# One fused image-and-text block on one core: decay factors of the text scans in PSUM, scans over pairs of sequences, text statistics in batches, weight rounding on POOL

## The chip, the cores and the metric

The kernel runs on one core of one Trainium2 chip, in one launch. The metric is the device time of a run in microseconds. Unless a line says otherwise, times in the text are counted from the start of the profiled span.

## The reference, cut to what matters

The input is 32 images and 32 texts of 128 tokens; the width is 256. Images become 16 tokens each, and image and text tokens form one sequence of 144. Then an RWKV attention with a layernorm ahead of it, then a gated feed-forward with a layernorm ahead of it, whose weights are quantised to 4 bits in blocks of 32 and whose activations are quantised to 16 bits with one scale for the whole tensor.

```python
h = concatenate([patches(x) @ W.T + b + pos, txt], axis=1)            # (32, 144, 256)
xm = mix of layernorm(h) and layernorm(h) one token earlier
k, v, r = exp(min(xm @ Wk.T, 60)), xm @ Wv.T, xm @ Wr.T
S = scan along the tokens: S[t] = decay * S[t-1] + y[t]               # y = k * v, and y = k
h = h + (sigmoid(r) * wkv / wk) @ Wo.T                                # wk, wkv from S and first
x = act_qdq(layernorm(h))                                             # one max over everything
up, gate = act_qdq(x @ dq(w_up).T), act_qdq(x @ dq(w_gate).T)
h = h + act_qdq(act_qdq(gate * sigmoid(gate)) * up) @ dq(w_down).T
dq(w): s = max|block of 32| / 7;  clip(round(block / s), -8, 7) * s
```

## The kernel before, in words

The program is written by hand for the five engines, with a semaphore for every handover, so each engine's order is the order in the source. PE multiplies and transposes, ACT evacuates PSUM and computes exp and tanh, DVE holds the scans, the reciprocals and the statistics, POOL the elementwise products, SP the DMA queue.

**Attention loop.** It has NV = 18 steps v. Step v handles one half of the channels (v % 2) of one group: v = 0 and 1 all the image tokens, and v = 2 to 17 four texts each. In one step DVE (lines 1124 to 1140) does, in this order: `negated_means` (L1033, waits for POOL's power L353), `s3d` (seed copy L1052, scan of the denominators L1058, 128x516, one instruction for four texts), `s4b` (maximum, L1093), `moments_of` (bn_stats L1022, bn_aggr L1025, variance L1028; rows of the second layernorm for chunk v - 3, and rows of one chunk of text for the first layernorm as long as there are any), `s3n` (seed copy L1071, product L1074, scan of the numerators L1080), `s3r` (reciprocal, L1089). POOL does, in one step: `quotient(v-1)` (L392), `denominator(v)` (L376), `numerator(v)` (L383, L386), `clamp(v+1)` (L369), the power (L353), `mix(v+3)` (L362, L365). The scan's first operand is `decay_txt`, a row of decay factors in SBUF with zeros at the seed columns; the second is `ke` or `kv`, in SBUF too.

PE computes three projections per step (L466), transposes (L459, L508) and the output projection `wo` (L496, L498) into two alternating banks, `O_BANK = (6, 7)`. ACT's order is in lines 780 to 811.

**Ahead of the loop** DVE takes the block maxima of the weights `w_gate` and `w_up` (`weight_steps`, L973 to L976), their overall maxima by way of a PE transpose and a matmul with ones (L529, L532), the text statistics of chunks 0 to 5, the image statistics out of PSUM, and rounds `w_gate` (`weight_values(0)`, L996 to L1003). `w_up` is rounded inside the loop (`weight_integers(1)` at v = 12, `weight_products(1)` at v = 14), and the maxima of `w_down` are taken at v = 16.

**Behind the loop** come the last four second-layernorm chunks, the maximum over all of x (L1158, then PE transpose L588, L1176, seven warm-up matmuls L515, matmul with ones L591, L1178), and the quantisation of x: ACT makes 16-bit integers (L820), DVE splits them into two fp16 parts (`x_parts`, L1187 and L1189). Then PE runs the gate product (L571), nine tiles of 6 x 6 matmuls. DVE, behind the first two `x_parts`, rounds `w_down` (L989 to L1003), then makes for every tile one `x_parts` and four maxima (L1203, L1208). Up product, sigmoid, down product and output follow; the change does not touch them.

```python
            for v in range(NV):
                if v >= 1:
                    negated_means(v + 2)
                s3d(v)
                if v >= 5:
                    s4b(v - 5)
                moments_of(v)
                s3n(v)
```

## Time and profile before

| what | value |
|---|---|
| median of 3 runs | 576.98 us (576.87 to 579.86) |
| the profiled execution | 577.01 us, span 575.2 us |
| mean granted TensorE clock | 0.932 |
| PE, DVE, ACT, POOL busy | 85%, 81%, 58%, 28% of the span |
| start, up to the first scan | 0 to 45.3 us |
| attention loop | 45.3 to 244.6 us |
| tail of the loop and scale of x | 244.6 to 272.4 us |
| gate product | 272.4 to 345.5 us |
| sigmoid, up and the products | 345.5 to 499.7 us |
| down product and output | 499.7 to 575.2 us |

A row of the timeline gives the start, the duration, the engine, the line, what it writes and reads, and in brackets the idle time of the engine just before it with what ended that time. A row of the groups gives engine, line, shape and count, then busy time and the mean of one in ns. The cuts between stages are the start of the first scan (L1058), of the last reciprocal (L1089), of the first gate matmul (L571), the last gate maximum, and the first down matmul (L647).

### The profile page before, as it was taken

The page shows a single profiled execution, that of the slowest core. Times are in us where ns is not written, and L with a number is a line of the kernel's source. Part 1 is how long each engine was busy: PE and PEld are TensorE (multiplying, and loading weights), DVE is VectorE, ACT ScalarE, POOL GpSimd, SP SyncE. Part 2 cuts the span into 40 slices and gives each one's busy share as a digit, 9 for nine tenths or more (in the row PEclk, how much of TensorE's full clock was granted, in tenths as well). Part 3 has the DMA queues.
Part 4 walks back from the last instruction along what each step waited for, and adds up shares of the span by engine and source line. Part 5 has one row for each costly group of instructions (what it writes and reads, how often), then busy time and mean ns, then how long its engine had stood idle before and what let it go on. Part 6 is the DMA issues. An engine that isn't in the chain of part 4 may idle for free.

```text
span 575.2 us, 7138 instructions
## 1 busy us (share of the span) xinstructions
PE 489.3 (85%) x2305; PEld 290.0 (50%) x2305; DVE 464.2 (81%) x633; ACT 334.2 (58%) x440; POOL 163.4 (28%) x158
## 2 busy tenths in 40 slices
PE   8538698879888779564999998999999899599997
PEld 6414364446445445353444454344444344488886
DVE  2657798899899999954999989999988998755553
ACT  2056556647656554334555549999869977534340
POOL 0156668876886787440000000000000000000000
PEclk9959878989899898867999999999999899799999
DMA  8800000000000000000000000000000000134343
GB/s 340 360 0 1 1 18 20 37 18 20 36 19 19 19 36 20 18 36 18 2 0 0 0 0 2 0 0 0 1 0 1 0 0 0 37 111 146 125 130 109
DMA packets 11871, 24.46 MB, mean 43 GB/s; under 512 B 1221, under 2 KB 5957, under 8 KB 11466
## 3 DMA queue, kind: packets, MB, share of 16 engines
q1 hardware_dynamic: 11552, 24.12, 11.4%
q8 instruction: 9, 0.15, 0.1%
q10 hardware_dynamic: 298, 0.09, 0.1%
q14 instruction: 12, 0.10, 0.1%
HBM read 14.77 MB, written 9.44 MB: 42 GB/s over the span
## 4 chain that ended last, share of the span: by engine, by line
PE 39%; DVE 36%; POOL 10%; issue 7%; ACT 6%; DMA 1%; POOLq 0%; ACTq 0%; DVEq 0%
PE PSUM L571 20%; PE PSUM L647 12%; DVE WORK L1058 6%; DVE gmax L1236 5%; DVE BIG L1246 5%; DVE st L1022 4%; DVE WORK L1080 4%; POOL BIG L383 3%; POOL rs L353 2%; PE PSUM L440 2%; DVE WORK L1074 2%; POOL WORK L369 2%; POOL BIG L386 1%; ACT WORK L915 1%; DVE xmax L1093 1%
## 5 line engine op out<-in xcount | busy, mean ns | idle before, releaser
L571 PE MATMUL PSUM<-XQ,WT 128*128 (+1 forms) x936 | 206.6, 383 | 11.0 <-ACT WORK L919 4.6
L571 PEld LDWEIGHTS PSUM<-XQ,WT 128*128 128x128 f16 x936 | 91.7, 99 | 125.1 <-issue 11.9
L466 PE MATMUL PSUM<-BIG 128*128 128x512 f32 x216 | 107.5, 634 | 21.4 <-POOL BIG L365 21.4
L466 PEld LDWEIGHTS PSUM<-BIG 128*128 128x128 f32 x216 | 41.3, 201 | 63.6 <-issue 39.2
L647 PE MATMUL PSUM<-WT,XQ 128*128 128x256 f16 x648 | 71.5, 274 | 0.0
L647 PEld LDWEIGHTS PSUM<-WT,XQ 128*128 128x128 f16 x648 | 63.6, 98 | 7.9 <-issue 0.2
L419 POOL PARTITION_ALL_REDUCE tot<-amax x3 | 1.1, 357 | 227.5 <-DVE amax L1158 227.5
L1089 DVE RECIPROCAL BIG<-BIG 128x512 f32<-128x512 f32 x18 | 60.0, 3332 | 0.1
L496 PE MATMUL PSUM<-BIG 128*128 128x256 f32 x144 | 44.6, 439 | 15.9 <-POOL BIG L392 15.9
L829 ACT COPY BIG<-PSUM 128x512 f32 (+1 forms) x54 | 31.5, 584 | 34.5 <-PE PSUM L571 34.5
L944 ACT ACTIVATE WORK<-BIG,sc 128x1536 int16 (+1 forms) x17 | 26.7, 1574 | 33.6 <-DVE XQ L1347 33.6
L496 PEld LDWEIGHTS PSUM<-BIG 128*128 128x128 f32 x144 | 31.2, 229 | 24.1 <-POOL BIG L392 12.6
L1058 DVE TENSOR_TENSOR_SCAN WORK<-BIG,WORK 128x516 f32<-128x516 f32 (+1 forms) x18 | 34.7, 1927 | 8.4 <-POOL WORK L369 7.8
L1355 DVE SCALAR_TENSOR_TENSOR WORK<-PSUM,sc,XQ 128x512 f32<-128x512 f32 x18 | 13.5, 750 | 32.8 <-PE PSUM L647 32.8
L1305 DVE TENSOR_TENSOR BIG<-WORK 128x1536 f32<-128x1536 int16 (+2 forms) x22 | 32.2, 1462 | 6.6 <-ACT WORK L919 6.5
L392 POOL TENSOR_TENSOR BIG<-BIG 128x512 f32<-128x512 f32 x18 | 36.0, 1998 | 4.7 <-DVE BIG L1089 4.7
L383 POOL TENSOR_TENSOR BIG<-BIG,WORK 128x512 f32<-128x512 f32 x18 | 24.0, 1332 | 43.5 <-DVE WORK L1080 37.8
L725 ACT ACTIVATE WORK<-PSUM 128x512 f32<-128x512 f32 x18 | 10.8, 599 | 40.2 <-PE PSUM L466 39.0
L1203 DVE TENSOR_REDUCE gmax<-BIG (+2 forms) x20 | 31.6, 1586 | 2.8 <-ACT BIG L829 2.8
L353 POOL TENSOR_TENSOR rs<-ve,mhalf 128x2 f32<-128x2 f32 (+2 forms) x24 | 22.1, 920 | 41.3 <-DVE ve L1028 41.1
L915 ACT ACTIVATE WORK<-BIG,sc 128x1536 int16 (+2 forms) x22 | 29.4, 1336 | 6.3 <-DVE sc L1171 4.3
L753 ACT ACTIVATE BIG<-WORK,first 128x512 f32<-128x512 f32 x18 | 13.0, 720 | 33.6 <-DVE WORK L1074 33.5
(135 smaller groups left out, 788.0 us busy)
## 6 DMA issues: line engine op xcount, KB each, us to landing
h_scratch<-WORK SPq DMA_DIRECT2D x18, 256.0 KB, 2.0
XQ<-h_scratch SPq DMA_DIRECT2D x18, 256.0 KB, 2.6
out<-WORK SPq DMA_DIRECT2D x16, 256.0 KB, 2.2
XQ<-in_txt SPq DMA_DIRECT2D x1, 2560.0 KB, 20.7
BIG<-in_tokx SPq DMA_DIRECT2D x3, 768.0 KB, 6.7
BIG<-in_proj SPq DMA_DIRECT2D x1, 1024.0 KB, 13.1
XQ<-in_txt SPq DMA_DIRECT2D x1, 1024.0 KB, 15.0
BIG<-in_wg SPq DMA_DIRECT2D x1, 768.0 KB, 9.6
```

The costliest lines, as they stand in the source:

```text
L353: nc.gpsimd.tensor_tensor(rs[k][:, a:b], ve[k][:, a:b], mhalf[:, 0:b - a], ALU.pow).then_inc(S["rs"], 1)
L383: nc.gpsimd.tensor_tensor(plain(r, v), plain(r, v), shifted(Pn[v % 2], v), ALU.add).then_inc(S["wkv"], 1)
L392: nc.gpsimd.tensor_tensor(r, r, z[v % 2], ALU.mult).then_inc(S["rw"], 1)
L466: last = nc.tensor.matmul(PSUM[:, bank, :], projT[n][:, ih, oh * P:(oh + 1) * P], x[ih], start=(ih == 0), stop=(ih == CH - 1))
L496: nc.tensor.matmul(PSUM[:, bank, s * C:(s + 1) * C], r, projT[3][:, ih, :], start=(ih == 0), stop=False)
L571: last = nc.tensor.matmul(PSUM[:, m, :], wT[a][:, ih, m * P:(m + 1) * P], xq[:, bass.ds(j, 1), 2 * b:2 * b + 2, ih, :].rearrange("p j r t ...
L647: last = nc.tensor.matmul(PSUM[:, p, s * C:(s + 1) * C], op[p][b][:, m, s * P:(s + 1) * P], wdT[a][:, m, :], start=(m == 0 and k == 0), st ...
L915: nc.scalar.activation(g2q[p][:, 0:(b - a) * FT], gate(j, a, b), ACT.Copy, scale=col("g2_factor")).then_inc(S["g2q_ready"], 1)
L1058: nc.vector.tensor_tensor_scan(Pd[v % 2][:, 0:width], row[v % CH], k[:, 0:width], 0.0, ALU.mult, ALU.add).then_inc(S["pd"], 1)
L1089: nc.vector.reciprocal(z[v % 2], z[v % 2]).then_inc(S["rec"], 1)
L1203: nc.vector.tensor_reduce(gmax[:, 0, bass.ds(n, 1)], gate(j, a, b), AX.X, ALU.max, apply_absolute_value=True).then_inc(S["g_max"], 1)
L1305: nc.vector.tensor_tensor(gate(j, a, b), g2q[p][:, 0:(b - a) * FT], uq[p][:, 0:(b - a) * FT], ALU.mult).then_inc(S["o_ready"], 1)
```

## The change

- **Scans.** `decay_txt` moves to PSUM (bank 7, 256 columns for each half of the channels, a zero in the middle). A text scan becomes two instructions over 256 elements, one for each pair of sequences, with the seed as initial value; ahead of them a copy writes the first column of the totals (2 elements).
- **Statistics.** The chunks 6 to 11 of the text are done ahead of the loop, 12 to 15 in the steps v = 0 to 3; the power and the negated means of a batch are one instruction. The second layernorm's negated means move from the head of the step to behind `s4b` of the next step.
- **Weights.** The rounding passes go to POOL, in fp32: product with the reciprocals, add and subtract 1.5 x 2^23, clip, product with the scales; each over 128x1536. `w_gate` ahead of the loop, `w_up` and `w_down` behind POOL's last power of the loop. DVE keeps the block maxima (now at start, v = 13 and v = 15) and the units, which for `w_up` and `w_down` come out of the maximum over x (one transpose and one matmul of three columns).
- **Banks.** One output bank: `wo(c)` waits for the evacuation of c - 1; the last chunk uses the transposes' bank. The second image transpose uses the other transposes' bank.
- **Order.** `w_up` is loaded behind the texts; one of the three early `prep` jobs moves from v = 0, 1 to v = 2, 3; `a4(NV-3)` goes ahead of `a4h(NV-2)` on ACT; six warm-up matmuls behind the matmul for x instead of seven ahead of it, and twelve new ones ahead of the first projection; POOL runs one all-reduce of no use to load its code.

```diff
+        DECAY = PSUM[:, DECAY_BANK, :]
+        decay_txt = [DECAY[:, h * 2 * NTXT:(h + 1) * 2 * NTXT] for h in range(CH)]
...
             sp.dma_start(raw_ffn[0], wg).then_inc(S["ffn_in0"], 16)
             load_txt(0)
-            sp.dma_start(raw_ffn[1], wu).then_inc(S["ffn_in1"], 16)
             sp.dma_start(proj_all, proj).then_inc(S["attn_in"], 16)
             load_txt(1)
             load_txt(2)
+            sp.dma_start(raw_ffn[1], wu).then_inc(S["ffn_in1"], 16)
...
+            def weight_integers(n):
+
+                wb, wi = blocks(n)
+                pool.wait_ge(S["wloc"], n + 1)
+                if n:
+                    pool.wait_ge(S["wdeq"], n)
+                nc.gpsimd.tensor_tensor(wi, wb, by_block(brec, n), ALU.mult).then_inc(S["wratio"], 1)
+                pool.wait_ge(S["wratio"], n + 1)
+                nc.gpsimd.tensor_scalar(wint, wint, MAGIC, -MAGIC, ALU.add, ALU.add).then_inc(S["wround"], 1)
+                pool.wait_ge(S["wround"], n + 1)
+                nc.gpsimd.tensor_scalar(wint, wint, WMAX, -WMAX - 1.0, ALU.min, ALU.max).then_inc(S["wint"], 1)
+
+            def weight_products(n):
+                wb, wi = blocks(n)
+                pool.wait_ge(S["wint"], n + 1)
+                pool.wait_ge(S["wscale"], n + 1)
+                nc.gpsimd.tensor_tensor(wb, wi, by_block(bmax, n), ALU.mult).then_inc(S["wdeq"], 1)
...
+            weight_integers(0)
+            rsqrt_txt(0)
+            rsqrt(1, 0, PX, ("ve_img", "rs_img"), 1)
+            weight_products(0)
+            rsqrt_txt(1)
             for v in range(-3, NV):
...
-                if v >= 0:
-                    rsqrt(3 + v)
+                if v >= 3:
+                    rsqrt_out(v - 3)
                 if v + 3 < NV:
                     mix(v + 3)
+                if v == -1:
+                    rsqrt_txt(2)
+                if v == 3:
+                    rsqrt_txt(3)
             quotient(NV - 1)
             for c in range(NV - 3, NALL):
-                rsqrt(c + 6)
+                rsqrt_out(c)
+            for n in range(1, 3):
+                weight_integers(n)
+                weight_products(n)
...
+            def scan(totals, terms, v, kind, s_out):
...
+                nc.vector.tensor_copy(segments(totals, v)[:, 0:GSEQ:2, 0], seeds[:, kind, h, of_group(v)][:, 0:GSEQ:2])
+                for at in range(0, GSEQ // 2 * PAIRW, PAIRW):
+                    ins = nc.vector.tensor_tensor_scan(totals[:, at + 1:at + 1 + 2 * NTXT], decay_txt[h], terms[:, at + 1:at + 1 + 2 * NTXT],
+                                                       terms[:, at:at + 1], ALU.mult, ALU.add)
+                ins.then_inc(s_out, 1)
...
             for v in range(NV):
-                if v >= 1:
-                    negated_means(v + 2)
                 s3d(v)
                 if v >= 5:
                     s4b(v - 5)
-                moments_of(v)
+                if v >= 4:
+                    s4n(v - 4)
+                if v >= 3:
+                    s4a(v - 3)
+                if v == 0:
+                    text_means(2)
+                if LN1_BATCHES[3][0] + v < NCH:
+                    text(LN1_BATCHES[3][0] + v, LN1_BATCHES[3][0] + v + 1)
...
                 s3n(v)
...
-                if v == NV - 6:
-                    weight_integers(1)
-                if v == NV - 4:
-                    weight_products(1)
-                if v == NV - 2:
+                if v == NV - 5:
+                    weight_steps(1)
+                if v == NV - 3:
                     weight_steps(2)
                 s3r(v)
...
             dve.wait_ge(S["x2_max"], NALL)
+            nc.vector.tensor_copy(amax[:, 1:3], wloc[:, 1:3]).then_inc(S["wloc"], 1)
+            dve.wait_ge(S["wloc"], 4)
...
+            nc.vector.tensor_scalar(xdiag[:], ident[0:3, 0:3], xtop[:], None, ALU.mult).then_inc(S["xdiag"], 1)
             dve.wait_ge(S["xall"], 1)
...
-            weight_units(2)
-            weight_values(2)
+            weight_unit(1, PSUM[:, O_BANK, P + 1:P + 2])
+            weight_unit(2, PSUM[:, O_BANK, P + 2:P + 3])
```

## Rows read from the trace of the kernel before

**Rows 1.** Busy time by stretch (PE, PEld, DVE, ACT, POOL, clock): loop, gate product.
```profile
45.30:244.60 199.30, 161.67 (x526) 95.42 (x524) 180.60 (x266) 112.95 (x206) 145.68 (x135) 0.92 0.06 20
272.40:345.50 73.10, 73.09 (x339) 33.65 (x340) 68.40 (x61) 38.91 (x62) 0.00 (x0) 0.98 0.00 0
```
**Rows 2.** Timeline of DVE, between the reciprocals of steps 13 and 14.
```profile
203.22 0.16 DVE L1033 SCALAR_TENSOR_TENSOR nm<-mv,rs 128x2 f32<-128x2 f32 x1 [0.72 <-POOL rs L353]
...
203.50 2.19 DVE L1058 TENSOR_TENSOR_SCAN WORK<-BIG,WORK 128x516 f32<-128x516 f32 x1
...
207.24 0.68 DVE L1028 TENSOR_SCALAR ve<-mv 128x2 f32<-128x2 f32 x1
```
**Rows 3.** Groups by shape: scan of the numerators, bn_stats from SBUF and PSUM, power.
```profile
L1080 DVE TENSOR_TENSOR_SCAN WORK<-BIG,WORK 128x516 f32<-128x516 f32 x16 | 19.7, 1232 | 0.5
...
L1022 DVE BATCH_NORM_STATS2 st<-XQ 128x6 f32<-128x256 f32 x32 | 11.4, 407 | 0.1
...
L353 POOL TENSOR_TENSOR rs<-ve,mhalf 128x4 f32<-128x4 f32 x9 | 9.2, 1023 | 26.7 <-DVE ve L1028 26.7
...
L1022 DVE BATCH_NORM_STATS2 st<-PSUM 128x6 f32<-128x256 f32 x4 | 1.4, 416 | 0.0
```
**Rows 4.** Timeline of POOL, over the same stretch.
```profile
201.90 0.61 POOL L369 TENSOR_SCALAR WORK<-WORK 128x512 f32<-128x512 f32 x1
...
203.42 1.18 POOL L365 TENSOR_TENSOR BIG<-BIG 128x512 f32<-128x512 f32 x1
204.55 2.20 POOL L392 TENSOR_TENSOR BIG<-BIG 128x512 f32<-128x512 f32 x1
```
**Rows 5.** Timeline of all engines: instructions of DVE that meet one of POOL.
```profile
64.14 1.26 POOL L386 TENSOR_TENSOR BIG<-BIG 128x512 f32<-128x512 f32 x1
64.53 1.89 DVE L1013 TENSOR_TENSOR WT<-PSUM,WT 128x512 f16<-128x512 f32 x3 [3.33 <-ACT WT L680]
...
72.07 1.18 DVE L1071 COPY WORK<-BIG 128x4 f32<-128x4 f32 x1
...
226.01 1.23 DVE L1033 SCALAR_TENSOR_TENSOR nm<-mv,rs 128x2 f32<-128x2 f32 x1 [0.72 <-POOL rs L353]
```
**Rows 6.** Timeline of the start: first maximum, image statistics, first normalisation.
```profile
22.20 0.48 DVE L980 TENSOR_REDUCE wmax<-PSUM 1x1 f32<-1x128 f32 x2 [4.63 <-PE PSUM L529]
...
26.12 1.42 DVE L1022 BATCH_NORM_STATS2 st<-PSUM 128x6 f32<-128x256 f32 x4
...
29.57 1.93 ACT L686 ACTIVATE WORK<-PSUM,nm,rs 128x256 f32<-128x256 f32 x4 [20.94 <-DVE nm L1033]
```
**Rows 7.** Busy time by stretch, columns as in rows 1: first projections, first gate matmuls.
```profile
40.30:43.90 3.60, 3.60 (x6) 1.56 (x7) 0.00 (x0) 0.00 (x0) 0.00 (x0) 0.54 0.00 0
...
272.40:275.40 3.00, 2.99 (x8) 1.04 (x9) 2.86 (x6) 0.14 (x1) 0.00 (x0) 0.50 0.02 5
```
**Rows 8.** Timeline of DVE: the reciprocals of steps 4, 10, 11 and 17.
```profile
96.91 3.33 DVE L1089 RECIPROCAL BIG<-BIG 128x512 f32<-128x512 f32 x1
...
164.53 3.33 DVE L1089 RECIPROCAL BIG<-BIG 128x512 f32<-128x512 f32 x1
...
175.25 3.33 DVE L1089 RECIPROCAL BIG<-BIG 128x512 f32<-128x512 f32 x1
...
244.62 3.33 DVE L1089 RECIPROCAL BIG<-BIG 128x512 f32<-128x512 f32 x1
```
**Rows 9.** Timeline of DVE: block maxima of a weight in step 16, up to its reciprocal.
```profile
232.29 1.73 DVE L973 TENSOR_REDUCE bmax<-WT 128x48 f32<-128x1536 f32 x1
...
235.71 3.35 DVE L1089 RECIPROCAL BIG<-BIG 128x512 f32<-128x512 f32 x1
```
**Rows 10.** Timeline of the tail: ACT's first integers of x.
```profile
269.93 2.19 ACT L820 ACTIVATE WORK<-XQ,sc 128x1024 int16<-128x1024 f32 x2 [3.19 <-DVE sc L1179]
```
**Rows 11.** Timeline of DVE in the gate product: end of the third split of x.
```profile
279.82 0.69 DVE L1189 TENSOR_TENSOR XQ<-WORK,XQ 128x1024 int16 x1 [0.16 <-DVE XQ L1187]
```
**Rows 12.** Waits, all engines: DVE's gate maxima (total us, times, longest).
```profile
DVE gmax L1203 <- ACT BIG L829: 2.8, 4, 1.4
```

More of the change, by code:

```diff
@@ L87, in fused_block @@
         decay_img = [cut("BIG", SEGW) for _ in range(CH)]
-        decay_txt = [cut("BIG", TXTW) for _ in range(CH)]
         parts = [WT[:, k * HID:(k + 1) * HID].bitcast(F16) for k in range(6)]
@@ L458, in t1 @@
                     at = s * C + v % CH * P
-                    last = nc.tensor.transpose(PSUM[:, T_BANK, k * P:(k + 1) * P], xn[c % 4][:, at:at + P], ident[:])
+                    last = nc.tensor.transpose(PSUM[:, t_bank(v), k * P:(k + 1) * P], xn[c % 4][:, at:at + P], ident[:])
                 last.then_inc(S["t1"], 1)
@@ L526, in _ @@
             pe.wait_ge(S["ones"], 1)
-            for n in range(2):
-                pe.wait_ge(S["wloc"], n + 1)
-                nc.tensor.transpose(PSUM[0:1, O_BANK[n], 0:P], wloc[:, n:n + 1], ident[:]).then_inc(S["wrow"], 1)
-            for n in range(2):
-                pe.wait_ge(S["wmax"], n + 1)
-                nc.tensor.matmul(PSUM[:, O_BANK[n], P:P + 1], ones[:], wmax[:, n:n + 1], start=True, stop=True
-                                 ).then_inc(S["wall"], 1)
+            pe.wait_ge(S["wloc"], 1)
+            nc.tensor.transpose(PSUM[0:1, O_BANK, 0:P], wloc[:, 0:1], ident[:]).then_inc(S["wrow"], 1)
+            pe.wait_ge(S["wmax"], 1)
+            nc.tensor.matmul(PSUM[:, O_BANK, P:P + 1], ones[0:1, :], wmax[:], start=True, stop=True).then_inc(S["wall"], 1)
             for v in range(-3, NV):
                 if v == -1:
+                    pe.wait_ge(S["wscale"], 1)
+                    warm_up(WARM[1])
                     pe.wait_ge(S["img_h"], PX)
@@ L587, in _ @@
             pe.wait_ge(S["loc"], 1)
-            nc.tensor.transpose(PSUM[0:1, O_BANK[0], 0:P], amax[:, 0:1], ident[:]).then_inc(S["xrow"], 1)
-            warm_up(WARM[1])
-            pe.wait_ge(S["xtop"], 1)
-            nc.tensor.matmul(PSUM[:, O_BANK[0], P:P + 1], ones[:], xtop[:], start=True, stop=True).then_inc(S["xall"], 1)
+            nc.tensor.transpose(PSUM[0:3, O_BANK, 0:P], amax[:, 0:3], ident[:]).then_inc(S["xrow"], 1)
+            pe.wait_ge(S["xdiag"], 1)
+            nc.tensor.matmul(PSUM[:, O_BANK, P:P + 3], ones[:], xdiag[:], start=True, stop=True).then_inc(S["xall"], 1)
+            warm_up(WARM[2], ident, DECAY_BANK)
             pe.wait_ge(S["xq_ready"], NALL)
@@ L761, in a4h @@
                     act.wait_ge(S[f"h2_out{c % 4}"], 16 * (c // 4))
-                nc.scalar.copy(h2[c % 4], PSUM[:, O_BANK[c % 2], :]).then_inc(S["h2_ready"], 1)
+                nc.scalar.copy(h2[c % 4], PSUM[:, o_bank(c), :]).then_inc(S["h2_ready"], 1)
             def a4(c):
@@ new lines, in spread, with variance, negated_means @@
+                dve.wait_ge(s_st, taken[names])
+                for s in range(len(rows)):
+                    nc.vector.bn_aggr(mv[k][:, a + s, :], st[k][:, a + s, :]).then_inc(s_mv, 1)
+                dve.wait_ge(s_mv, taken[names])
+            def variance(k, a, b, done):
+                nc.vector.tensor_scalar(ve[k][:, a:b], mv[k][:, a:b, 1], LN_EPS, None, ALU.add).then_inc(S[done], 1)
+            def negated_means(k, a, b, made, done, count):
+                dve.wait_ge(S[made], count)
+                nc.vector.scalar_tensor_tensor(nm[k][:, a:b], mv[k][:, a:b, 0], -1.0, rs[k][:, a:b], ALU.mult, ALU.mult
+                                               ).then_inc(S[done], 1)
@@ L1054, in s3d @@
                 dve.wait_ge(S["ke_min"], v + 1)
+                if v == 0:
+                    dve.wait_ge(S["wdeq"], 1)
                 if v >= 2:
                     dve.wait_ge(S["den"], v - 1)
-                row, width = (decay_img, SEGW) if image(v) else (decay_txt, TXTW)
-                nc.vector.tensor_tensor_scan(Pd[v % 2][:, 0:width], row[v % CH], k[:, 0:width], 0.0, ALU.mult, ALU.add
-                                             ).then_inc(S["pd"], 1)
+                scan(Pd[v % 2], k, v, 0, S["pd"])
                 if image(v):
@@ L1078, in s3n @@
                     dve.wait_ge(S["wkv"], v - 1)
-                row, width = (decay_img, SEGW) if image(v) else (decay_txt, TXTW)
-                nc.vector.tensor_tensor_scan(Pn[v % 2][:, 0:width], row[v % CH], k[:, 0:width], 0.0, ALU.mult, ALU.add
-                                             ).then_inc(S["pn"], 1)
+                scan(Pn[v % 2], k, v, 1, S["pn"])
                 if image(v):
```

256 lines of the change are left out of this document (129 added, 127 removed).

## The prediction, made before the changed kernel ran

> **What bounds the kernel now.** I read the stages first, then the loop's timeline engine by engine, then the waits. In the attention loop DVE is busy 180.6 of 199.3 us, PE 161.7, POOL 145.7 [rows 1]. The timeline shows why DVE loses even more than its busy time tells. In one step the negated means idle 0.72 us until POOL's power is done; then the scan of the denominators takes 2.19 us [rows 2], where its twin over the same width takes 1.23 [rows 3]. It started 0.08 us behind POOL's mix, waited for it, and then held POOL's quotient, which shows 2.20 instead of about 1.2 [rows 4]. So some DVE instructions and POOL's exclude each other, and the first one finishes. It hits small ones too: a copy of 4 columns took 1.18, a negated mean of 2 columns 1.23, the variance 0.68 instead of 0.16 [rows 2, 5]. It does not hit an instruction with one operand in PSUM: three low parts ran through in 1.89 beside a POOL product [rows 5]. In the gate product PE is full (73.09 of 73.10) and DVE nearly (68.40) [rows 1].
>
> **The sum's base.** The profiled execution took 577.01 us around its span of 575.2; the median of the runs is 576.98, so nothing is to be shifted.
>
> **Start (-4.5).** The image statistics start at 26.12; the first maximum, for which DVE had idled 4.63, was there at 22.20 [rows 6]. What stood between (text statistics, second maximum, two unit chains) now lies ahead or behind, so ACT's first normalisation moves from 29.57 to about 26.0. With a bank of its own for the second image transpose the first projection can start at 35.9 instead of 40.30, 4.4 earlier. POOL is no hindrance: its first three rounding passes (3.5, 1.8, 1.8; below) need only the block maxima of w_gate, which were done before DVE's idle time began, one weight ahead of 22.20 - 4.63 = 17.6; the fourth follows the unit at about 27 and ends near 31, then come a power and mix(0), some 3 us before it is missed. The first projections ran at a granted clock of 0.54 for 3.6 us [rows 7]; twelve warm-up matmuls end just before them now, so I take the other level (half the time, -1.7). Given back: in step 0 the means of chunks 6 to 11 wait for a power 12 columns wide, which POOL starts only behind mix(2) and DVE's first scan. Four columns take 1.02 [rows 3]; between that and three times that I estimate 2.3; the numerators of step 0 queue behind it. In step 3 the third low part waits for ACT's copy, some 2 us; the 8-wide power ahead of quotient(3) costs 1.7. Steps 1 to 4 gain the loop's 0.3 to 0.9 each. Walked to the reciprocal of step 4 this leaves -4.5; with every collision lost and a slow clock -1, with none -7.
>
> **Loop, steps 5 to 17 (-5.6).** A step without text statistics takes 10.72 (175.25 - 164.53), one with them 11.27 (a sixth of 164.53 - 96.91 = 67.6) [rows 8]. Gone are the wait for the power (0.72), the scan's wait (2.19 less 1.23 = 0.96) and the variance's (0.5), as it now falls elsewhere. New are two copies and two further scan starts; the small copies show 0.16 each and overlap by half, and I put the fixed part of a scan at 0.1, together 0.35. But the remaining small instructions still meet POOL. Laid on the step of [rows 2, 4]: DVE is free at 202.5, as POOL's clamp ends (201.90 + 0.61). The seed copy slips in; the new copy meets the power and waits 0.6, to 203.2. The scans then run beside the mix, no longer held. The negated means come at the middle of the quotient and wait 0.8; the variance waits 0.1 for the denominators. New waits 1.5, so 10.72 - 0.72 - 0.96 - 0.5 + 0.35 + 1.5 = 10.4. For steps 4 to 10: 67.6 - 62.4 = 5.2 saved; one step 0.3; for 11 to 17, which took 69.4, six steps are 62.4 and two block maxima of a weight 3.42 each [rows 9], 0.1 saved. DVE's rounding of w_up, gone from steps 12 and 14, is thus paid back by the maxima that come in. Bounds of the period: 9.2 if no small instruction is ever held (PE's 161.7 over 17.6 steps), 11.6 if PSUM does not free the scan.
>
> On the scans' source: statistics over 256 columns take 416 ns from PSUM and 407 from SBUF [rows 3], so I add nothing for it (64 scans by 9 ns are 0.6). The Trainium skill (VectorE: DVE Perf Modes, the section on the TRN2 errata) puts VectorE's fixed cost at 120 cycles for a PSUM source and 58 for an SBUF one at 0.96 GHz; by that an estimate of 65 ns more for each scan, 4.1 us in all, would bring the sum to 575.
>
> **Tail (+1).** No row shows POOL's long passes; by thirds of the width, a product over 1536 columns costs 3 x 1.18 = 3.5, a clip 3 x 0.61 = 1.8 [rows 4]. POOL starts the passes for w_up in the moment its last power ends, which is what held a negated mean [rows 5]: there 1.2, here 3.5. Behind it stand the last normalisation, its transpose, the last maximum. Then the new copy of two maxima meets the clip, 1.5. The small product for three totals adds 0.5. Against it: one normalisation and its round through PE leave the chain, as a4(15) no longer stands behind both evacuations (some -2.3), and the matmul for x no longer waits for seven warm-ups, where DVE and then ACT idled (3.19 for ACT [rows 10]); -2.1. Sum about +1; -4 if nothing is held.
>
> **Gate product (+3).** Ahead of the third split of x, which ended at 279.82 [rows 11], DVE did the whole of w_down. Now it has two unit chains there, but POOL runs product, then three passes and a product again, 14 us. The scale of w_down waits for w_up's product (3.5); the unit of gate for the next pass; the split's two instructions for the clip and perhaps the last product. By walking, the split ends 4, 6 or 9 us later than before, as one or two races of 0.1 us fall. DVE's slack to the end of the stage is 2.8 [rows 12], so +1.3, +3 or +6.5; I take the middle. Six warm-ups now end at the first gate matmul, which ran at 0.50 for 3 us [rows 7]; PE's gain of up to 1.5 is lost as long as DVE ends last, so nothing.
>
> **At nothing.** w_up loads behind the texts (its maxima are due at step 13; SP's queue only brings texts earlier). One output bank: a whole step lies between an evacuation and the next output projection; if ACT ran late, PE would stand with the value and gate projections behind it. POOL's empty all-reduce lies in a stage where POOL is at 0.00 [rows 1].
>
> 577.0 - 4.5 - 5.6 + 1 + 3 = 570.9, I say **571**; own range 565 to 577.
>
> **Rivals.** *PE becomes the bound:* the small instructions find POOL between two of its own. Period 9.2: 13 steps by 1.2 less, 555. For it: DVE's step without waits is 8.9 (10.4 - 1.5); against it: six port instructions in each step. *No gain:* the new copy waits for the mix instead of the power, 0.3 in each of 13 steps, and the gate product loses 2 more: 571 + 3.9 + 2 = 577. For it: the copy and the mix are 0.1 apart. *POOL's rounding holds DVE (slower):* the price by thirds is too low for operands repeated by block. Place: the last negated mean, the copy of maxima, the units. At twice the price the tail grows by 5 and the gate product by 8, 584; from passes of 4.5 us on it decides against the change. *The scan stays held (slower):* its initial value is another SBUF operand. 13 steps by 1.2, 587; the low parts [rows 5] speak against it. The Trainium skill (SBUF — State Buffer, Who interferes with whom) says that one SBUF input outside two-port modes does not contend; no run here shows it for a scan.
>
> **How the numbers follow.** Forecast 0.45, PE bound 0.2, no gain 0.12, POOL's rounding 0.15, scan held 0.08. A measurement tells about 0.5% from no change, 574.1 to 579.9. Faster: three quarters of the forecast and PE bound, 0.54; same: the rest of the forecast and no gain, 0.22; slower 0.24. Low 556 takes in most of PE bound, high 583 most of the rounding.
>
> **What would show it.** Right: L1058's successors at 0.6 to 0.7 each beside POOL's mix, quotients at 1.2, copies of 2 columns at 0.6 or more, reciprocals 10.4 apart, the first projection near 36, a last negated mean of 3 us or more, the third split of x several us behind. Wrong: reciprocals 9.2 or 11.5 apart; no long negated mean; POOL passes far from 3.5 and 1.8.

## The result, and the profile after

The changed kernel takes 552.4 us (median of 4 runs, 552.16 to 553.78) against 577.48 for the kernel before on the same chip: ratio 0.956, 95% interval 0.953 to 0.960. The prediction said 571 with a range of 556 to 583; the direction was right, the gain four times as large. The profiled execution took 552.41 around a span of 550.6. In what follows PE is TensorE, DVE VectorE, ACT ScalarE and POOL GpSimd.

Timeline of DVE after: the reciprocals of steps 4 and 17 [rows 8], the reciprocal that gives the scale of x, and the end of the gate product. Columns: start, duration, engine, line, operation, output<-inputs, shape, count; in brackets the idle time before it and what ended that.
```profile
92.11 3.32 DVE L1129 RECIPROCAL BIG<-BIG 128x512 f32<-128x512 f32 x1
...
219.30 3.32 DVE L1129 RECIPROCAL BIG<-BIG 128x512 f32<-128x512 f32 x1
...
245.31 0.16 DVE L1235 RECIPROCAL sc<-sc 128x1 f32<-128x1 f32 x1
...
322.29 0.17 DVE L1212 TENSOR_REDUCE amax<-gmax 128x1 f32<-128x20 f32 x1
```
The same four points before are 96.91 and 244.62 [rows 8], and these two:
```profile
269.73 0.16 DVE L1179 RECIPROCAL sc<-sc 128x1 f32<-128x1 f32 x1
...
345.48 0.17 DVE L1158 TENSOR_REDUCE amax<-gmax 128x1 f32<-128x20 f32 x1
```
Stage by stage:

| stage | before | after | difference | predicted |
|---|---|---|---|---|
| to the reciprocal of step 4 | 96.91 | 92.11 | -4.8 | -4.5 |
| step 4 to step 17 | 147.71 | 127.19 | -20.5 | -5.6 |
| to the scale of x | 25.11 | 26.01 | +0.9 | +1 |
| gate product | 75.75 | 76.98 | +1.2 | +3 |
| the rest of the span | 229.7 | 228.3 | -1.4 | 0 |

So nearly the whole error lies in the loop. One step of it after, first DVE between two reciprocals, then POOL beside it; before, [rows 2, 4] showed the same stretch.
```profile
139.00 3.32 DVE L1129 RECIPROCAL BIG<-BIG 128x512 f32<-128x512 f32 x1
142.25 0.14 DVE L1094 COPY WORK<-BIG 128x4 f32<-128x4 f32 x1
142.44 0.17 DVE L1084 COPY WORK<-BIG 128x2 f32<-128x2 f32 x1
142.52 1.39 DVE L1086 TENSOR_TENSOR_SCAN WORK<-PSUM,WORK 128x256 f32<-128x256 f32 x2
143.82 0.66 DVE L1133 TENSOR_REDUCE xmax<-BIG 128x1 f32<-128x512 f32 x1
144.40 0.15 DVE L1055 SCALAR_TENSOR_TENSOR nm<-mv,rs 128x2 f32<-128x2 f32 x1
...
145.53 0.19 DVE L1051 TENSOR_SCALAR ve<-mv 128x2 f32<-128x2 f32 x1
145.63 0.16 DVE L1113 COPY WORK<-BIG 128x4 f32<-128x4 f32 x1
...
146.55 0.30 DVE L1084 COPY WORK<-BIG 128x2 f32<-128x2 f32 x1
...
148.07 3.32 DVE L1129 RECIPROCAL BIG<-BIG 128x512 f32<-128x512 f32 x1
```
```profile
142.33 0.70 POOL L352 TENSOR_TENSOR rs<-ve,mhalf 128x2 f32<-128x2 f32 x1
...
143.26 1.18 POOL L397 TENSOR_TENSOR BIG<-BIG 128x512 f32<-128x512 f32 x1
144.40 1.29 POOL L424 TENSOR_TENSOR BIG<-BIG 128x512 f32<-128x512 f32 x1
145.66 1.18 POOL L408 TENSOR_TENSOR BIG<-BIG,WORK 128x512 f32<-128x512 f32 x1
```
The step takes 9.07 us, forecast 10.4. The scans (1.39 a pair) run beside POOL's power and mix and nobody waits. And the small instructions, which I had expected to lose 1.5 us, lose almost nothing: the new copy (142.44) passes *during* the power, the negated means (144.40) come in the moment the mix gives way to the quotient, the numerators' seeds (145.63) in the moment the quotient gives way to the product. Only the numerators' copy (146.55) waits, 0.13 us. No DVE instruction of the step has idle time ahead of it. PE is close behind: over the three steps from 139 to 166 it is busy 26.39 of 27.00 us, so relieving DVE could gain some 0.2 us a step (an estimate from these two numbers) before PE bounds it.

### The profile page after: what moved, and what is told of

Read it like the earlier page. It is cut to its first block, busy times and chain, and to the rows that moved or that the text cites. A ratio compares the mean times of both kernels' runs of the same rounds, so it can differ in the third digit from the quotient of the medians.

```text
span 550.6 us, 7262 instructions
## 1 busy us (share of the span) xinstructions
PE 481.8 (87%) x2324; PEld 287.4 (52%) x2324; DVE 460.4 (84%) x688; ACT 333.4 (61%) x440; POOL 181.9 (33%) x169
## 4 chain that ended last, share of the span: by engine, by line
PE 31%; DVE 22%; ACT 5%; issue 3%; POOL 1%; DVEq 0%; ACTq 0%; POOLq 0%
PE PSUM L615 15%; PE PSUM L691 13%; DVE gmax L1292 5%; DVE BIG L1302 5%; DVE gmax L1264 3%; DVE gmax L1259 2%; ACT WORK L960 1%; ACT WORK L964 1%; DVE WORK L1309 1%; PE PSUM L555 1%; ACT WORK L905 1%; PE PSUM L536 1%; DVE gmax L1366 1%; DVE amax L1206 1%; DVE nm L1055 1%
## 5 line engine op out<-in xcount | busy, mean ns | idle before, releaser
L506 PE MATMUL PSUM<-BIG 128*128 128x512 f32 x216 | 106.0, 625 | 17.3 <-POOL BIG L397 17.3
L506 PEld LDWEIGHTS PSUM<-BIG 128*128 128x128 f32 x216 | 40.8, 199 | 58.9 <-issue 36.3
L536 PE MATMUL PSUM<-BIG 128*128 128x256 f32 x144 | 39.8, 401 | 7.8 <-POOL BIG L424 7.8
L1086 DVE TENSOR_TENSOR_SCAN WORK<-PSUM,WORK 128x256 f32<-128x256 f32 x64 | 44.2, 732 | 0.0
L536 PEld LDWEIGHTS PSUM<-BIG 128*128 128x128 f32 x144 | 28.9, 216 | 13.9 <-POOL BIG L424 6.0
L415 POOL TENSOR_TENSOR BIG<-BIG,WORK 128x512 f32<-128x512 f32 x18 | 21.3, 1181 | 42.7 <-DVE WORK L1086 23.9
L768 ACT ACTIVATE WORK<-PSUM 128x512 f32<-128x512 f32 x18 | 10.7, 597 | 36.5 <-PE PSUM L506 28.5
L1302 DVE CUSTOM_DVE_ANT_0 BIG<-WORK 128x1536 f32<-128x1536 int16 (+1 forms) x20 | 31.7, 1589 | 0.4 <-ACT WORK L912 0.4
L1366 DVE TENSOR_REDUCE gmax<-BIG 128x1 f32<-128x1536 f32 (+2 forms) x22 | 31.9, 1454 | 0.0
L1264 DVE TENSOR_REDUCE gmax<-BIG (+1 forms) x18 | 31.3, 1742 | 0.0
```

Of the source, the lines that this page charges most:

```text
L506: last = nc.tensor.matmul(PSUM[:, bank, :], projT[n][:, ih, oh * P:(oh + 1) * P], x[ih], start=(ih == 0), stop=(ih == CH - 1))
L536: nc.tensor.matmul(PSUM[:, bank, s * C:(s + 1) * C], r, projT[3][:, ih, :], start=(ih == 0), stop=False)
L1086: ins = nc.vector.tensor_tensor_scan(totals[:, at + 1:at + 1 + 2 * NTXT], decay_txt[h], terms[:, at + 1:at + 1 + 2 * NTXT], terms[:, at:at ...
L1264: nc.vector.tensor_reduce(gmax[:, 4, bass.ds(n, 1)], gate(j, a, b), AX.X, ALU.max).then_inc(S["g_tops"], 1)
L1302: nc.vector.tensor_tensor_reduce(gate(j, a, b), gate_buffer(n)[:, 0:(b - a) * FT], sq[p][:, 0:(b - a) * FT], -1.0, 0.0, ALU.mult, ALU.max, ...
L1366: nc.vector.tensor_reduce(gmax[:, 3, bass.ds(n, 1)], gate(j, a, b), AX.X, ALU.max, apply_absolute_value=True).then_inc(S["o_max"], 1)
```

## The experiments

All but the last are single runs. They are compared with the changed kernel's 552.4, which did not run beside them; the kernel before, which did, took 575.0 to 577.9 there. A total is thus good to a few us; times inside a trace are much finer, and the verdicts rest on those.

**Which part gave the loop its gain: four kernels around one step.** They speak of a step without text statistics, 10.72 before and 9.06 after. That steps 5 to 10 took 0.6 us more before, with text statistics, and none of that after, is read from the traces; no run undoes it alone, nor the banks or the order on ACT.

*means_first* undoes the order alone:
```
+                if v >= 4:
+                    s4n(v - 4)
                 s3d(v)
                 if v >= 5:
                     s4b(v - 5)
-                if v >= 4:
-                    s4n(v - 4)
```


> The changed kernel with one thing undone: the negated means of the attention output stand ahead of the scan of the denominators again, as they did before. Theory (the loop is a fixed dance of two engines, DVE has no idle time and no hold in a step of 9.06 us): the means wait for POOL's power, which ends 0.78 us after DVE is free (143.03 against 142.25 in the step that starts at 139.00), so the period is at least 9.06 + 0.65 = 9.7 us, and up to 10.8 if the seed copy behind it then meets POOL's mix, which starts 0.23 us after the power; over the 12 steps 5 to 17 without block maxima some 8 to 20 us, total 560 to 572. Rival (TensorE, busy 26.39 of 27.00 us there, sets the period and DVE has slack to give): 9.1 to 9.3, total within 3 us of 552.4.

569.51 us; the steps are 10.66 to 10.71 apart. Timelines of DVE and of POOL in one of them:
```profile
149.37 0.16 DVE L1055 SCALAR_TENSOR_TENSOR nm<-mv,rs 128x2 f32<-128x2 f32 x1 [0.73 <-POOL rs L352]
...
149.64 1.12 DVE L1084 COPY WORK<-BIG 128x2 f32<-128x2 f32 x1
```
```profile
149.56 1.18 POOL L397 TENSOR_TENSOR BIG<-BIG 128x512 f32<-128x512 f32 x1
```
The wait for the power is back (0.73), and what stands behind it falls into the mix: the same copy that took 0.17 beside the power now takes 1.12. So the order was worth 1.6 us a step, not 0.72, because it also decides what the next instruction meets.

*decay_sbuf* undoes the place of the decay rows alone:
```
         decay_img = [cut("BIG", SEGW) for _ in range(CH)]
+        decay_txt = [cut("BIG", 2 * NTXT) for _ in range(CH)]
...
-        decay_txt = [DECAY[:, h * 2 * NTXT:(h + 1) * 2 * NTXT] for h in range(CH)]
```


> The changed kernel with the two rows of decay factors of the text scans in SBUF instead of PSUM; scans over pairs, copies and order stay. Theory of the prediction (an operand in PSUM is what lets the scan and POOL's instructions run beside each other): either POOL's mix is held until the second scan ends (it shows 1.8 us or more instead of 1.18), or the second scan is held by the mix (a pair shows 2 us or more instead of 1.38), and what follows shifts against POOL; period 9.7 to 10.5 instead of 9.06, total 561 to 571. Rival (cutting the scan into pairs, or the shifted order, frees it): mix 1.18, pair 1.2 to 1.4, period within 0.1 of 9.06, total within 2 us of 552.4, or 4 us below it if a source in PSUM makes each of the 64 scans some 65 ns longer.

561.79 us; 9.47 to 9.53 a step. Timelines of DVE and of POOL in one:
```profile
146.37 1.39 DVE L1085 TENSOR_TENSOR_SCAN WORK<-BIG,WORK 128x256 f32<-128x256 f32 x2
...
148.25 0.51 DVE L1054 SCALAR_TENSOR_TENSOR nm<-mv,rs 128x2 f32<-128x2 f32 x1
```
```profile
146.17 0.71 POOL L351 TENSOR_TENSOR rs<-ve,mhalf 128x2 f32<-128x2 f32 x1
...
147.18 1.55 POOL L396 TENSOR_TENSOR BIG<-BIG 128x512 f32<-128x512 f32 x1
```
The first scan, now with two operands in SBUF, runs through beside the power; the second one holds the mix (1.55 for 1.18), the mix holds the negated means (0.51). My rule for scans holds, but only 0.4 us came back where I expected 0.65 or more, since in this order the scan meets the power first and the power holds nobody.

Does the source cost anything by itself? One line of the program in each trace (count, then ns minimum/median/maximum), the changed kernel and then this one:
```profile
L1086 DVE TENSOR_TENSOR_SCAN WORK<-PSUM,WORK x64: 716/731/746, 66.3 to 218.7; 128x256 f32<-128x256 f32 x64
```
```profile
L1085 DVE TENSOR_TENSOR_SCAN WORK<-BIG,WORK x64: 718/740/1830, 66.0 to 227.8; 128x256 f32<-128x256 f32 x64
```
Nothing: 716 and 718 at least. The 65 ns a scan that the prediction estimated from the Trainium skill (VectorE: DVE Perf Modes, the section on the TRN2 errata) do not show here for a scan with one operand in PSUM.

*sbuf_and_first* undoes both (the two edits above).

> The changed kernel with both undone: decay rows in SBUF and the negated means ahead of the scan. Theory (the two parts together make the loop's gain; everything else in the loop is small): the period comes back near the 10.72 us of before, 10.4 to 11.2, total 569 to 580. Rival (each part alone already gives the whole gain, or a third part does, such as the variance's place or the statistics' batches): period under 10.1, total under 566.

585.51 us against 575.0 for the kernel before beside it, and 11.76 to 11.78 a step. Timelines of DVE and of POOL:
```profile
157.17 1.12 DVE L1083 COPY WORK<-BIG 128x2 f32<-128x2 f32 x1
158.21 2.48 DVE L1085 TENSOR_TENSOR_SCAN WORK<-BIG,WORK 128x256 f32<-128x256 f32 x2
```
```profile
157.09 1.18 POOL L396 TENSOR_TENSOR BIG<-BIG 128x512 f32<-128x512 f32 x1
158.23 1.27 POOL L423 TENSOR_TENSOR BIG<-BIG 128x512 f32<-128x512 f32 x1
```
The copy is held by the mix, the scan by the quotient: 2.7 us a step over the changed kernel, against 1.6 and 0.4 for each part. Neither forecast held: the theory expected the period of before. That kernel has the same order and the same source and took 10.72 [rows 8]: the pairs, with their extra copy held 1 us by the mix, are here a loss of 1 us a step. With the rows in PSUM alone (*means_first*, 10.7) they break even; with the new order too they pay. What undivided scans would take in the new order no run shows.

*means_before_max* adds no work and no wait; it swaps two instructions:
```
-                if v >= 5:
-                    s4b(v - 5)
                 if v >= 4:
                     s4n(v - 4)
+                if v >= 5:
+                    s4b(v - 5)
```


> The changed kernel with two DVE instructions swapped in every step: the negated means ahead of the maximum of the second normalisation instead of behind it. No work and no wait is added. Theory (the small instructions of DVE and POOL's exclude each other still; in the changed kernel they only happen to fall between two instructions of POOL's): the means come at 143.8 into POOL's mix (143.26 to 144.44), show 0.7 to 0.8 us instead of 0.15, and what follows meets POOL elsewhere; period 9.6 to 10.5, total 559 to 570. Rival (such small instructions are not held here at all): means 0.15 to 0.2, period 9.06, total within 2 us of 552.4.

560.03 us; 10.02 to 10.04 a step. Timelines of DVE and of POOL:
```profile
146.50 0.63 DVE L1055 SCALAR_TENSOR_TENSOR nm<-mv,rs 128x2 f32<-128x2 f32 x1
...
148.71 0.80 DVE L1051 TENSOR_SCALAR ve<-mv 128x2 f32<-128x2 f32 x1
```
```profile
145.94 1.18 POOL L397 TENSOR_TENSOR BIG<-BIG 128x512 f32<-128x512 f32 x1
...
148.30 1.18 POOL L408 TENSOR_TENSOR BIG<-BIG,WORK 128x512 f32<-128x512 f32 x1
```
Both end as POOL's instruction ends (147.13 and 147.12; 149.51 and 149.48). So the holds of small instructions are real, and a swap brings 1.0 us of them back. The changed kernel does not escape them by their kind but by their moment. The moment repeats as long as POOL's first product of a step starts 0.22 to 0.25 us behind DVE's reciprocal (139.25 and 148.29 for 139.00 and 148.07). It does so at the reciprocals of steps 6 to 12, released by ACT at one and by DVE's scan at the next.

**The tail.** *tail_order* lets POOL's rounding of w_up wait for the last negated mean, and copies the two maxima inside the loop:
```
+            pool.wait_ge(S["nm"], NALL)
             for n in range(1, 3):
                 weight_integers(n)
...
                 if v == NV - 3:
                     weight_steps(2)
+                    dve.wait_ge(S["wloc"], 3)
+                    nc.vector.tensor_copy(amax[:, 1:3], wloc[:, 1:3]).then_inc(S["wloc"], 1)
```


> The changed kernel with two waits moved at the end of attention: POOL's rounding of w_up starts only when the last negated mean is done (0.2 us later), and DVE copies the two weight maxima inside the loop, right after the second block maximum, instead of in the tail. Theory (in the tail DVE's small instructions are held by POOL's passes): the last negated mean shows 0.15 us instead of 2.73 and the copy 0.16 instead of 3.52, some 6 us; but then the 3x3 product for the three totals comes at about 238 into POOL's rounding pass of 5.41 us (about 237.7 to 243.1) and is held to its end, so that the scale of x is ready near 244.3 instead of 245.5, and the total falls by 1 to 2 us, to 550.5 to 551.5. Rival (the passes hold the long small instructions by chance of their start only, the 3x3 product slips through): scale of x near 239.5, total near 547, with the first splits of x held instead.

551.27 us. The mean took 0.16, the copy was out of the way, and the 3x3 product started at 237.42 and took 4.52, to the end of POOL's rounding pass (236.53, 5.38 us). The scale of x came at 242.80, but step 6 happened to take 9.08 here instead of 10.67, so only about 1 us of that is the tail's. Out of one hold into the next, as expected; that the total fell into the expected range is luck, as step 6's gain went again behind the gate product.

*one_column* leaves everything in place and cuts the three held instructions into single columns:
```
-            nc.vector.tensor_copy(amax[:, 1:3], wloc[:, 1:3]).then_inc(S["wloc"], 1)
+            nc.vector.tensor_copy(amax[:, 1:2], wloc[:, 1:2])
+            nc.vector.tensor_copy(amax[:, 2:3], wloc[:, 2:3]).then_inc(S["wloc"], 1)
...
-            nc.vector.tensor_scalar(xdiag[:], ident[0:3, 0:3], xtop[:], None, ALU.mult).then_inc(S["xdiag"], 1)
+            for k in range(3):
+                ins = nc.vector.tensor_scalar(xdiag[:, k:k + 1], ident[0:3, k:k + 1], xtop[:], None, ALU.mult)
+            ins.then_inc(S["xdiag"], 1)
```
and the last negated mean likewise.

> The changed kernel with the three held instructions of the tail written one column at a time: the last negated mean as two instructions of 128x1, the copy of the two maxima as two of 128x1, the 3x3 product as three of 3x1; nothing is moved. Theory (an instruction that writes one element in each partition is not held by POOL: in the changed kernel three of them pass at 0.15 us each beside POOL's product that starts at 249.98, and the next one, of 48 columns, shows 2.30): the means show 0.15 each instead of 2.73, the copies 0.15 each instead of 3.52, the products 0.15 to 0.2 each instead of 0.47 although they now meet the long pass; scale of x near 240 instead of 245.5, total 546.5 to 548.5. Rival (the width does not matter, those three fell into the first half microsecond of POOL's instruction): the first of each pair is held to the end of the pass; scale of x 244 or later, total 551 to 553.

551.46 us, scale of x at 241.97. Timelines of DVE and of POOL:
```profile
234.39 2.79 DVE L1082 SCALAR_TENSOR_TENSOR nm<-mv,rs 128x1 f32<-128x1 f32 x2 [0.21 <-POOL rs L352]
...
239.15 0.15 DVE L1213 COPY amax<-wloc 128x1 f32<-128x1 f32 x1
...
240.66 0.44 DVE L1241 TENSOR_SCALAR xdiag<-ident,xtop 3x1 f32<-3x1 f32 x3
```
```profile
237.19 5.38 POOL L377 TENSOR_SCALAR WORK<-WORK 128x1536 f32<-128x1536 f32 x1
```
In the changed kernel the mean and the copy had shown, the copy to the end of POOL's pass from 237.50 to 242.88:
```profile
234.70 2.73 DVE L1055 SCALAR_TENSOR_TENSOR nm<-mv,rs 128x2 f32<-128x2 f32 x1 [0.21 <-POOL rs L352]
...
239.38 3.52 DVE L1206 COPY amax<-wloc 128x2 f32<-128x2 f32 x1
```
Half right: copies and products of one column pass 2 to 4 us into POOL's longest pass, where two columns waited for its end; a negated mean of one column still waits (2.79 for both). The total lies where the rival had it, 551 to 553, but its mechanism shows only in the mean. This bears on what the Trainium skill states (SBUF — State Buffer, Who interferes with whom): copies and products with a scalar can contend with GpSimd, in a mode that uses both ports, while an instruction with two SBUF inputs contends through its second input. It fits these rows; that a single column keeps out of that mode is my inference. It does not fit the power, which reads SBUF too and held nothing. Of the 3.3 us at the scale of x only 0.9 stayed at the end: the gate product took 0.6 more, and the granted clock over the up product was 0.98 here and 1.00 in the changed kernel, which one run can't tell from chance.

*rounding_forms* prices POOL's rounding: w_gate in two joined passes, w_up in three plain ones.
```
+                if n == 0:
+                    nc.gpsimd.tensor_scalar(wint, wint, MAGIC, MAGIC + WMAX, ALU.add, ALU.min).then_inc(S["wround"], 1)
...
+                    nc.gpsimd.tensor_scalar(wint, wint, MAGIC - WMAX - 1.0, -MAGIC, ALU.max, ALU.add).then_inc(S["wint"], 1)
...
+                if n == 1:
+                    nc.gpsimd.tensor_scalar(wint, wint, MAGIC, None, ALU.add).then_inc(S["whalf"], 1)
...
+                    nc.gpsimd.tensor_scalar(wint, wint, -MAGIC, None, ALU.add).then_inc(S["wround"], 1)
```


> The changed kernel with POOL's rounding passes over 128x1536 written in three forms, one for each weight: w_gate in two passes that each join an addition with a bound (add, min; max, add), w_up in three passes of one addition, one addition, and the two bounds, w_down as it is (two additions 5.41 us, two bounds 1.47 us). The integers are the same. It measures a price the prediction had at 1.8 us for each pass. Theory (an addition in fp32 costs POOL some 2.7 us per 1536 columns, a bound less): the joined passes show 2.7 to 3.5 us each, the single additions 2.7 each, w_gate is ready 1 us earlier. Rival (only a pass of two additions leaves a fast path): the joined passes and the single additions show 1.5 to 1.8 us, w_gate's passes end 3.5 us earlier and the first projection moves from 36.6 to 33 to 35, total 2 to 4 us less.

557.85 us, dearer than both theories. Timeline of POOL: one of the two joined passes of w_gate, then a single addition and the two bounds of w_up:
```profile
17.29 5.42 POOL L378 TENSOR_SCALAR WORK<-WORK 128x1536 f32<-128x1536 f32 x1
...
239.82 4.10 POOL L383 TENSOR_SCALAR WORK<-WORK 128x1536 f32<-128x1536 f32 x1
...
248.16 1.47 POOL L387 TENSOR_SCALAR WORK<-WORK 128x1536 f32<-128x1536 f32 x1
```
A single addition costs 4.1 us, each of the three pairs with an addition 5.4, the two bounds 1.47. The kernel's form, both additions in one pass and the bounds in another (6.9), is the cheapest of the three (10.8 and 9.7).

**The start.** *no_warmups* sets the second entry of WARM from 12 to 0.

> The changed kernel without the twelve warm-up matmuls ahead of the first projections. Theory of the prediction (they bring the clock up for the projections, 1.7 us): the first projections show a granted clock near 0.5 instead of near 1 and take about twice as long for some 3 us, the reciprocal of step 0 starts 1 to 2 us later, total 553.5 to 554.5. Rival (the transposes ahead suffice, or the first steps wait for POOL and ACT anyway): reciprocal of step 0 within 0.5 us of 48.8, total within 1 us of 552.4.

554.16 us, reciprocal of step 0 at 51.07 instead of 48.84. Stretches of the first projections: without the warm-ups, then the changed kernel. The columns are those of [rows 1], with the granted clock behind POOL.
```profile
36.72:40.30 3.58, 3.58 (x5) 1.41 (x6) 0.00 (x0) 0.00 (x0) 0.00 (x0) 0.50 0.00 0
```
```profile
36.50:38.50 2.00, 1.92 (x6) 0.94 (x7) 0.03 (x1) 0.00 (x0) 0.00 (x0) 1.00 0.00 0
```
0.50 is the lower level (1.2 GHz), 1.00 the higher: without the warm-ups, four projections take 3.75 us instead of 1.96. The prediction's term of 1.7 is confirmed: 1.8 here, 2.2 by the reciprocal of step 0.

**A better kernel.** *maxima_in_gaps* takes the block maxima of w_up and w_down out of steps 13 and 15 and puts them where DVE waits for ACT in the tail:
```
+            weight_steps(1)
             s4a(NV - 2)
+            weight_steps(2)
             s4a(NV - 1)
```


> The changed kernel with the block maxima of w_up and w_down moved out of the loop's steps 13 and 15 into the tail, ahead of the statistics of the last two chunks, where DVE had idled 3.39 and 2.28 us for ACT's evacuation. Theory (DVE is the bound in the loop, so its two steps of 12.52 and 11.62 us fall to about 9.1 to 9.5): the last reciprocal starts 5 to 6.5 us earlier, near 213.5; in the tail the first group fits (3.4 us), the second is 1.1 to 1.5 us too long; scale of x 3.5 to 5.5 earlier; total 547 to 549. Rival (TensorE takes over where DVE is relieved): those steps stay at 10 us or more, total 550 to 552.

547.27 us: the two steps fall from 12.52 and 11.62 to 9.05 and 9.05, the last reciprocal starts at 211.20 (8.1 earlier, of which 1.6 is step 6, 9.10 here), the scale of x comes at 238.80, 6.5 earlier. DVE bounded those two steps, not PE.

*rounding_between_splits* lets each POOL pass of w_up and w_down start when a split of x is done:
```
+                if slots[0]:
+                    pool.wait_ge(S["xl"], slots[0])
...
-                weight_integers(n)
+                weight_integers(n, (3 * n, 3 * n + 1, 3 * n + 2))
```


> The changed kernel with POOL's rounding of w_up and w_down taken out of the tail and cut up: each pass (the third and the last product together) starts when a split of x is done, from the third on, so that it ends before the next split. No instruction is added, POOL only waits. Theory (POOL's passes cost only through the DVE instructions that they hold): the last negated mean and the copy of the maxima show 0.15 us, scale of x near 239.5 instead of 245.5 (some 6 us); every split shows 0.43 and 0.69 us where the third showed 1.86 and 4.31 (5.1 us), of which TensorE, 2 to 3 us behind DVE at the end of the gate product, lets 1 to 3 through; total 543.5 to 546. Rival (the weights come too late for the transposes of w_up and w_down behind the gate product): the gate product ends early, but the gap behind it grows beyond 3 us; total over 548.

546.4 us, scale of x at 240.61. Timeline of DVE, tail and third split; the second fence has the third split of the changed kernel.
```profile
235.55 0.16 DVE L1061 SCALAR_TENSOR_TENSOR nm<-mv,rs 128x2 f32<-128x2 f32 x1 [0.21 <-POOL rs L352]
...
237.69 0.17 DVE L1212 COPY amax<-wloc 128x2 f32<-128x2 f32 x1
...
249.11 0.43 DVE L1249 CAST XQ<-WORK 128x1024 int16 x1 [2.80 <-ACT WORK L871]
249.69 0.69 DVE L1251 TENSOR_TENSOR XQ<-WORK,XQ 128x1024 int16 x1 [0.16 <-DVE XQ L1249]
```
```profile
254.12 1.86 DVE L1243 CAST XQ<-WORK 128x1024 int16 x1 [1.07 <-ACT WORK L865]
256.14 4.31 DVE L1245 TENSOR_TENSOR XQ<-WORK,XQ 128x1024 int16 x1 [0.16 <-DVE XQ L1243]
```
The holds are gone (2.73 and 3.52 in the tail, 5.1 in the split before this edit), the tail is 4.9 us shorter, the gate product 1.7. The total is just above the 543.5 to 546 expected: behind the gate product DVE waits 1.09 for ACT again, as in the kernel before.

*spread_and_gaps* joins the last two.

> The rounding between the splits together with the block maxima in the gaps of the tail. Theory (the two gains lie in different stages and add up): 5 us less than the rounding between the splits alone, 538.5 to 541. Rival (without POOL's passes in the tail DVE's chain is shorter there, so the maxima no longer fit beside it): 2 to 4 us less, 540 to 543.

537.25 us: 9.1 below the rounding between the splits alone, 1.3 of it in steps 6 and 7 (9.08 and 9.05 for 9.72 and 9.66), which differ from run to run (the next part has the cause). It is below both expected ranges. The last reciprocal starts at 211.72 and the scale of x comes at 231.68; with POOL silent in the tail the maxima fit even better.

*all_three* also moves two powers of the start:
```
-            weight_integers(0)
-            rsqrt_txt(0)
-            rsqrt(1, 0, PX, ("ve_img", "rs_img"), 1)
+            weight_integers(0, between=(lambda: rsqrt_txt(0), lambda: rsqrt(1, 0, PX, ("ve_img", "rs_img"), 1)))
```


> As the run before, and POOL's first two powers each one place earlier: that of the first text chunks between the product and the rounding pass of w_gate, that of the image tokens between the rounding and the bounds. Theory (the image normalisation waits for its negated means, at 26.71 us in the changed kernel, behind POOL's passes): those means 1.5 us earlier, the first projection and the reciprocal of step 0 0.8 to 1.6 us earlier, total 537 to 540. Rival (POOL's mixes, not the normalisation, are what the first projection waits for; they start when POOL's products are done, as before): no change against the run before.

539.74 us (median of 6, 535.25 to 540.64) against 576.89 (median of 11): ratio 0.934, interval 0.931 to 0.937. This beats both kernels; from *spread_and_gaps*, a single run inside this spread, it can't be told. The third part adds nothing at its own place: the image power ends 1.4 us earlier, but its negated means then start 0.03 us behind POOL's pass of the bounds and the two groups take 1.52 us, done at 26.94 as before (26.87); the reciprocal of step 0 starts at 48.93.

## Why the prediction was wrong where it was

**Start: right,** -4.5 against -4.8, though a price under it was wrong. ACT's first normalisation came at 26.91, not 26.0: POOL's rounding pass took 5.41 instead of 1.8, and its powers, next in order, started only at 24.62. The first projection started at 36.58 for the 35.9 I gave, at the higher clock. That the steps up to 4 made this up again, and 0.3 more, is luck.

**Loop: the step that failed is the sentence "the new copy meets the power and waits 0.6", and with it the term "+1.5 new holds".** The other terms stand to 0.15 or better: the fixed part of a scan, which I had put at 0.1 without a row, shows as 0.16 (1.39 for a pair, 1.23 for one of twice the width). The wait for the power (0.73 in means_first), the scan's hold and the variance (0.19 now, 0.68 before) are gone; 10.72 - 0.72 - 0.96 - 0.5 + 0.35 = 8.89, and 9.07 was measured, which leaves 0.18 for new holds instead of 1.5; the rows show 0.13 of it, at 146.55. Of 1.5, 0.6 was a hold that the runs don't show: the copy passed the power in 0.17 us in all 12 steps where they met. And 0.8 followed from it, by these rows though no run tests it alone: had the copy waited, the negated means would have come 0.6 us later, into the middle of the quotient, as I wrote. Without it they come at its very start. The trace of before had a row against me that I did not look up. It shows POOL's power over 8 columns at the start, and DVE beside it:
```profile
33.12 3.08 POOL L353 TENSOR_TENSOR rs<-ve,mhalf 128x8 f32<-128x8 f32 x1 [3.88 <-DVE ve L1028]
```
```profile
32.95 1.75 DVE L996 TENSOR_TENSOR WORK<-BIG,brec 128x1536 int16<-128x1536 f32 x1
34.74 0.25 DVE L997 TENSOR_SCALAR bmax<-bmax,wfac 128x48 f32<-128x48 f32 x1
35.02 0.56 DVE L998 TENSOR_SCALAR WORK<-WORK 128x1536 int16<-128x1536 int16 x1
```
DVE's product (L996) had started 0.17 us ahead of the power, which shows 3.08 instead of the 1.64 it takes after: it was held to the product's end (34.70). But the two DVE instructions in its second half took the same 0.25 and 0.56 as where POOL was silent (at 275.60 and 275.88). So the power can be held, and holds nothing itself. I had taken POOL's products and its power for one kind.

From the period to the sum: 13 steps by 1.34 are 17.4 more than forecast. Given back are 1.6 in step 6 and 1.8 in steps 14, 16 and 17, where the negated means show 0.84; the two steps with maxima took 0.8 less than put down for them. That leaves 14.8; the term missed by 14.9.

Step 6 is the one steady step that DVE does not bound, and its cause is TensorE's clock. Four projections in the changed kernel, then the same four in *tail_order*:
```profile
97.59 3.56 PE L506 MATMUL PSUM<-BIG 128*128 128x512 f32 x4 [2.43 <-POOL BIG L397]
```
```profile
97.31 1.98 PE L507 MATMUL PSUM<-BIG 128*128 128x512 f32 x4 [0.75 <-POOL BIG L397]
```
PE had idled 2.43 us for POOL's mix, and from 97.5 to 101.5 the granted clock was 0.59; in *tail_order* it had idled 0.75 us, and the clock was 1.00. The late projections make ACT late, ACT makes POOL's products late (102.99, 1.83 us behind the reciprocal), and DVE's new copy starts at 106.19, just behind POOL's clamp. The seed copy's hold there (1.14 at 104.41) is not on that path. The other runs with this order of the loop part the same way: 2.4 to 2.9 us idle and 2.6 to 3.5 us for the four projections where step 6 is long (*one_column* and *decay_sbuf*, and by about half as much *rounding_between_splits* and *all_three*), 0.75 and 1.98 where it is short. Up to 1.6 us of a total hangs on which of the two happens.

**Tail: right in sum, wrong in parts.** The last mean was held 2.73 (3.5 predicted), the copy of the maxima 3.52 (1.5), by products of 2.78 (3.5), bounds of 1.47 (1.8) and a rounding pass of 5.41 (1.8). That errors of both signs came to +0.9 for +1 is luck. Thirds of a width were some 25% dear for the operations that the trace shows, and no price for one that it doesn't.

**Gate product: the wrong one of three branches.** From the scale of x to the end of the third split it took 10.8 before and 15.1 after: the branch of "4 us later", priced +1.3, measured +1.2. I took the middle one. The end of the kernel, which I had put at no change, gave it back: the low parts behind the gate product, which had waited 1.09 for ACT, no longer wait.

**Rivals.** What happened is the first one's condition, "the small instructions find POOL between two of its own", with 0.2 and 555. Its name was off: in the steady stretch from 139 to 166 DVE and PE are both busy 26.4 of 27.0 us, and it is DVE that has no gaps. The 9.2 that I took for PE's bound is its mean over the whole loop, and too high for this stretch (8.9). *No gain* did not happen, since the copy comes 0.8 us ahead of the mix; where it meets the mix it does wait (1.12, *means_first*). That scans would stay held is refuted. The rival that POOL's rounding costs more came true for one pass of four, 5.41 us, beyond the 4.5 from which I let it decide against the change; yet tail and gate product lost 2.1 together, as only a pass that meets something on the path counts. The chances as written add up to 0.23 for same and 0.23 for slower, not 0.22 and 0.24.

## What to carry to other kernels

Where two engines exclude each other, lay the new order of both on one time axis and ask for each small instruction which one of the other engine's it meets; look up in the trace whether that pair, and not a relative, holds. Such a schedule is worth as much as the work removed: one swapped pair of instructions cost 1.0 us of a step of 9. And long passes of the helper engine belong where the other has nothing small to do, between two of its steps, by a wait that costs nothing.

## What the runs showed that was not expected

- POOL's power (0.70 for 2 columns, 1.64 for 8) held no copy, no scan from SBUF and no negated mean, although POOL's product holds a copy of 2 columns to its end. It was itself held by a product of DVE that had started first (3.08 for 8 columns). Why is open.
- On POOL an addition of a constant over 128x1536 in fp32 takes 4.1 us, two of them 5.4, a minimum and a maximum together 1.47, a product of two operands 2.78.
- One-column copies and products pass beside POOL's pass, two- and three-column ones wait (3.52, 4.52), and a one-column negated mean, with two operands in SBUF, waits too.
- A scan over 256 columns takes as long with its factors in PSUM (716 ns at least) as in SBUF (718).
